# Expert registers loaded amid the products, low halves on VectorE, and maxima turned first in the second attention

**Profile.** The page is one execution under the profiler, slowest core; times in us unless marked ns, Lnnn a source line. Parts: engine busy times, 40 slices in busy tenths (PEclk is TensorE's granted clock), DMA queues, the critical chain, the costliest instruction groups (busy, mean ns, idle before and its releaser), DMA issues. The chain is left out here.

```text
span 1727.9 us, 46320 instructions
## 1 busy us (share of the span) xinstructions
PE 1340.8 (78%) x16924; PEld 976.5 (57%) x16924; DVE 1341.1 (78%) x2820; ACT 1191.0 (69%) x2029; POOL 942.5 (55%) x1132
## 2 busy tenths in 40 slices
PE   1699999756676776774999999999868628888886
PEld 0577777524444444443666766676657516666664
DVE  7799999757888888885789999999778825555553
ACT  1799999788877787762788888888741115555553
POOL 1466555427777777783334343434214657776775
PEclk9999999979999999996999999999985569999999
DMA  9400000090000000000000000000001222222220
GB/s 314 126 4 4 4 3 4 3 285 1 1 1 1 1 1 1 1 1 18 2 3 3 3 3 22 21 24 18 3 1 57 91 79 77 77 79 80 80 54 20
DMA packets 64218, 67.88 MB, mean 39 GB/s; under 512 B 14091, under 2 KB 59663, under 8 KB 64016
## 3 DMA queue, kind: packets, MB, share of 16 engines
q1 hardware_dynamic: 54208, 47.96, 9.4%
q0 software_dynamic: 7440, 17.06, 2.8%
q10 hardware_dynamic: 2368, 0.02, 0.1%
HBM read 35.14 MB, written 32.88 MB: 39 GB/s over the span
## 5 line engine op out<-in xcount | busy, mean ns | idle before, releaser
L775 ACT ACTIVATE a_exp<-a_score_t 128x1024 f32<-128x1024 f32 x256 | 263.5, 1029 | 37.0 <-PE a_score_t L566 36.1
L1160 POOL TENSOR_TENSOR b_hidden<-b_hidden,b_shifted 128x508 f32<-128x508 f32 x128 | 161.6, 1262 | 119.9 <-DVE b_hidden L1010 119.9
L840 POOL TENSOR_TENSOR a_split<-ctx,a_split 128x256 f16<-128x256 f32 x64 | 42.9, 670 | 271.1 <-ACT a_split L794 271.1
L1167 POOL TENSOR_TENSOR b_hidden<-b_hidden,b_scales 128x512 f32<-128x512 f32 x128 | 168.1, 1317 | 2.3 <-ACT b_scales L1142 2.3
L941 PE MATMUL b_hid<-b_x_turned,w1t 128*128 128x512 f16 x512 | 139.7, 398 | 26.4 <-DVE b_hidden L1010 23.1
L697 DVE TENSOR_REDUCE a_neg_max<-a_score 128x8 f16<-128x1024 f32 x128 | 156.0, 1219 | 1.8 <-PE a_score L551 1.2
L694 DVE TENSOR_REDUCE a_maxes<-a_score 128x8 f32<-128x1024 f32 x128 | 155.5, 1215 | 0.2
L1346 PE MATMUL e_bank<-e_wt,e_turned 128*128 x1092 | 150.1, 279 | 0.1
L1010 DVE SCALAR_TENSOR_TENSOR b_hidden<-b_hid,taps,b_hidden 128x508 f32<-128x508 f32 x128 | 94.8, 741 | 53.6 <-ACT b_shifted L1122 53.6
L806 ACT ACTIVATE a_k_turned<-a_turn 128x1024 f16<-128x1024 f16 x128 | 130.8, 1022 | 5.6 <-PE a_turn L601 5.6
L963 PE MATMUL b_peaks<-ident,b_hidden 128*128 128x128 f32 x512 | 85.3, 292 | 56.8 <-ACT b_hidden L1102 48.4
(11 more groups left out here) (250 smaller groups left out, 3962.4 us busy)
## 6 DMA issues: line engine op xcount, KB each, us to landing
e_rows<-blank SPq DMA_DIRECT2D x1, 12012.0 KB, 38.7
e_page<-e_rows SPq DMA_DIRECT2D x91, 132.0 KB, 2.1
x<-in_x SPq DMA_DIRECT2D x3, 2048.0 KB, 18.5
ctx<-in_ctx SPq DMA_DIRECT2D x1, 4096.0 KB, 26.9
a_q_turned<-a_neg_max_t SPq DMA_DIRECT2D x256, 2.0 KB
ctx<-in_ctx SPq DMA_DIRECT2D x1, 3072.0 KB, 16.4
a_exp<-in_L_ffn_w SPq DMA_DIRECT2D x2, 1024.0 KB, 9.2
x<-in_x SPq DMA_DIRECT2D x1, 1536.0 KB, 16.1
```

The source lines that it names most:

```text
L775: nc.scalar.activation(exp32[:, u % 2, 2 * p:2 * p + 2, :], score_t[:, :].rearrange("p (g n) -> p g n", g=2), ACT.Exp, scale=DH ** -0.5 / ...
L1160: nc.gpsimd.tensor_tensor(dst, dst, shifted[:, c % 2, :].rearrange("p (t k) -> p t k", k=P)[:, :, 0:P - 1], ALU.add).then_inc(conv_ok, 1)
L1167: nc.gpsimd.tensor_tensor(h, h, scales[:, (u - back) % 2, :], ALU.mult).then_inc(mult_ok, 1)
```

**Timings so far.**

| what | value |
|---|---|
| median of three runs | 1731.82 us |
| profiled execution, its own time | 1729.68 us |
| span of its profile | 1727.9 us |
| TensorE matmul busy | 1340.8 us (78%) |
| VectorE busy | 1341.1 us (78%) |
| ScalarE busy | 1191.0 us (69%) |
| GpSimd busy | 942.5 us (55%) |

**Computes.**

```python
def _L1_xattn_ref(q, k, v, Wq, Wk, Wv):        # 16 heads of 16
    qp, kp, vp = relu(q @ Wq.T), relu(k @ Wk.T), relu(v @ Wv.T)
    A = softmax(NORM * einsum('bqhd,bkhd->bhqk', qh, kh))
    return einsum('bhqk,bkhd->bqhd', A, vh)

def _L1_ffn_ref(hidden_states, ...):           # 8 experts, 2 for each token
    topk_idx, topk_weight = _gate(xf, gate_weight, e_score_correction_bias)
    for e in range(E):
        combine_w = jnp.where(topk_idx == e, topk_weight, 0.0).sum(-1)
        g = xf @ gate_proj[e].T
        u = xf @ up_proj[e].T
        y = y + combine_w[:, None] * ((silu(g) * u) @ down_proj[e].T)
...
x = x + tanh(g_xattn[0]) * _L0_xattn_ref(_layernorm(x), ctx, ctx)
x = x + tanh(g_ffn[0]) * _L0_ffn_ref(_layernorm(x), ...)
x = x + tanh(g_xattn[1]) * _L1_xattn_ref(_layernorm(x), ctx, ctx, Wq, Wk, Wv)
x = x + tanh(g_ffn[1]) * _L1_ffn_ref(_layernorm(x), ...)
```

**Patch.** There are three edits. TensorE loads the two expert numbers of page s+1 within the first products of page s-1, one behind the first four products and one behind the next four; those of pages 0 and 1 are loaded ahead of the loop. VectorE makes the tokens' low half in place of GpSimd, between the addition of the input and the activation. In the second attention TensorE turns the maxima before the first half of the scores in place of behind it; VectorE takes the layer norm's statistics right after the copy of the maxima, one step later than before.

```diff
--- before.py
+++ after.py
@@ -352,7 +352,7 @@
     L = layer
     scale = WS if layer else 1.0
     TL, SL, EL, VL = (n + L for n in (1, 2, 3, 4)) if layer else (1, 2, 3, 5)
-    FL, STATS = VL + 1, VL + (2 if layer else 3)
+    FL, STATS = VL + 1, VL + 3
     last_lag = STATS
     moved = MOVED[layer]
     unit = scale * scale if layer else -1.0
@@ -642,12 +642,12 @@
                     if run_exps and not layer:
                         reach(pe, q_copied, min(i - TL, TILES))
                         turn_maxima(i - EL, uE)
-                    if run_scores:
-                        do_scores(i - SL, uS, 0)
                     if run_exps and layer:
                         if inside(i - 2, TILES):
                             reach(pe, ql_ok, i - 1)
                         turn_maxima(i - EL, uE)
+                    if run_scores:
+                        do_scores(i - SL, uS, 0)
                     if run_project:
                         turn_split(i - 1, (u - 1) % UNROLL)
                     scores_t_pass(0)
@@ -720,6 +720,8 @@
                     if run_exps:
                         reach(dve, m_turn, i - (EL - 1))
                         nc.vector.tensor_copy(neg_max_t[:, uE % 2, :], neg_turned).then_inc(m_copied, 1)
+                    if layer and inside(i - STATS, TILES):
+                        take_stats(i - STATS)
                     if run_project:
                         reach(dve, s_turn, i)
                         reach(dve, kv_proj, i - 2)
@@ -755,8 +757,6 @@
                                                        in1=k_stack[:, (u - 1) % 2, :, 0, :], op0=ALU.max, op1=ALU.subtract).then_inc(kl_ok, 1)
                     if not layer and run_fin:
                         divide(i - FL, uF)
-                    if layer and inside(i - STATS, TILES):
-                        take_stats(i - STATS)
 
                 if layer:
                     write_steps(step, UNROLL, TILES, last_lag)
@@ -1337,10 +1337,18 @@
                                                        m.ident16[:, :])
                     last.then_inc(in_turn, 1)
 
-                def first_products(g, chosen):
+                def load_experts_of(g, k):
+                    if k == 0:
+                        pe.wait_ge(page_in[g % PR], 16 * (g // PR + 1))
+                    at = page[0:1, g % PR, FIRST + k:FIRST + k + 1].bitcast(I32)
+                    chosen.setdefault(g, []).append(pe.value_load(at, min_val=0, max_val=(EXPERTS - 1) * D))
+
+                def first_products(g, chosen, ahead):
                     pe.wait_ge(in_copied, g + 1)
                     reach(pe, acts_ok, g - 1)
                     for n, (part, wpart) in enumerate(terms):
+                        if n and ahead is not None:
+                            load_experts_of(ahead, n - 1)
                         for d in range(DC):
                             for k in range(TOP):
                                 last = nc.tensor.matmul(both_ps[g % 2][:, k * D:(k + 1) * D], turned[:, g % 2, part, d, :],
@@ -1369,14 +1377,15 @@
                     last.then_inc(down_ok, 1)
 
                 chosen = {}
+                for k in range(TOP):
+                    load_experts_of(0, k)
+                for k in range(TOP):
+                    load_experts_of(1, k)
                 for s in range(PAGES + 3):
                     if inside(s, PAGES):
-                        pe.wait_ge(page_in[s % PR], 16 * (s // PR + 1))
-                        chosen[s] = [pe.value_load(page[0:1, s % PR, FIRST + k:FIRST + k + 1].bitcast(I32), min_val=0, max_val=(EXPERTS - 1) * D)
-                                     for k in range(TOP)]
                         turn_tokens(s)
                     if inside(s - 1, PAGES):
-                        first_products(s - 1, chosen[s - 1])
+                        first_products(s - 1, chosen[s - 1], s + 1 if inside(s + 1, PAGES) else None)
                     if inside(s - 3, PAGES):
                         second_products(s - 3, chosen[s - 3])
                     if inside(s - 2, PAGES):
@@ -1566,7 +1575,12 @@
                     nc.vector.scalar_tensor_tensor(out=x, in0=out_ps[g % 2][:, 0:D], scalar=res_gate[:, 0:1], in1=x,
                                                    op0=ALU.mult, op1=ALU.add).then_inc(sum_ok, 1)
 
+                def low(g):
+                    dve.wait_ge(high_ok, g + 1)
+                    nc.vector.tensor_tensor(parts[:, g % 2, 1, :], centred[:, g % 2, :], parts[:, g % 2, 0, :], ALU.subtract).then_inc(low_ok, 1)
+
                 centre(0)
+                low(0)
                 for s in range(PAGES + 4):
                     if inside(s, PAGES):
                         copy_tokens(s)
@@ -1574,6 +1588,8 @@
                         centre(s + 1)
                     if inside(s - 4, PAGES):
                         add_input(s - 4)
+                    if inside(s + 1, PAGES):
+                        low(s + 1)
                     if inside(s - 1, PAGES):
                         activate(s - 1)
...
@@ -1684,10 +1700,6 @@
                         nc.gpsimd.indirect_dma_start(rows_in, bass.IndirectOffsetOnAxis(ap=index[:, t:t + 1], axis=0), m.rows_sb[:, t, :], None,
                                                      bounds_check=PAGES * P - 1, oob_is_err=False).then_inc(scattered, 16)
 
-                def low(g):
-                    pool.wait_ge(high_ok, g + 1)
-                    nc.gpsimd.tensor_tensor(parts[:, g % 2, 1, :], centred[:, g % 2, :], parts[:, g % 2, 0, :], ALU.subtract).then_inc(low_ok, 1)
-
                 def low_acts(g):
                     pool.wait_ge(ahigh_ok, g + 1)
                     nc.gpsimd.tensor_tensor(a_parts[:, g % 2, 1, :], acts[:, g % 2, :, :].rearrange("p k i -> p (k i)"), a_parts[:, g % 2, 0, :],
@@ -1699,12 +1711,9 @@
                     nc.gpsimd.indirect_dma_start(out_rows, bass.IndirectOffsetOnAxis(ap=page[:, s, TOKEN:TOKEN + 1].bitcast(U32), axis=0),
                                                  page[:, s, 0:D], None, bounds_check=TILES * P - 1, oob_is_err=False).then_inc(stored[s], 16)
 
-                low(0)
                 for s in range(PAGES + 4):
                     if inside(s - 2, PAGES):
                         low_acts(s - 2)
-                    if inside(s + 1, PAGES):
-                        low(s + 1)
                     if inside(s - 4, PAGES):
                         scatter(s - 4)
```

**After the run.** Run time stayed within half a per cent, down by 0.45%.

| | before | after |
|---|---|---|
| median, 20 runs each | 1728.66 us (1724.36 to 1734.45) | 1723.28 us (1715.65 to 1727.43) |
| ratio, with its 95% interval | | 0.9955 (0.9944 to 0.9967) |
| span of the profile | 1727.9 us | 1720.3 us |
| second attention, first to last turn of the split | 416.5 us | 407.6 us |
| pages, first to last turn of the tokens | 298.5 us | 300.0 us |

The kernel became 0.45% faster: 5.4 us by the two medians, 7.8 us by the ratio, not the 23 and 1 us of the forecast. The last two lines of the table are differences of two times from the trace: an instruction's rows give the start of its first and its last execution. They say at once that the pages, where the gain was expected, gave nothing, and that the second attention gave all of it.

What follows compares the result with a forecast made beforehand. In the last stage TensorE, pausing 0.65 us per page for two register loads, was taken to set the page, with no wait on another engine. Sum: 1731.8 - 23 (pages) - 1 (second attention) = 1708 us, range 1674 to 1733.

Steps and rivals of the forecast that it cites:

- The pages' 23 us: Last stage: expert loads moved behind the first two groups of four products gain 0.25 us per page over 91 pages.
- the cover: First products of a page: about 0.4 us of queued products hides part of each register load of roughly 0.45 us.
- no cover gives none: Pages: if queued products hide nothing of the moved loads, the gain is zero; full cover would give 59 us.
- half cover: Pages: each moved load shows some 0.2 of roughly 0.45 us, leaving 0.4 of the 0.65 us pause; 23 us gained.
- The low half on VectorE: Pages: adds about 0.4 us to VectorE's 1.9 us, in a gap waiting for silu; takes nothing from the bound.
- 1 us was counted: Second attention: maxima turned before the scores; their transfer starts about 0.3 us earlier, which rarely matters; 1 us gained.
- the right loop: Second attention: TensorE's turn of the split, VectorE's copy (waiting 0.34 us for it), row maximum, back to the scores.
- theory M: Follow-up theory, second attention: changing array shape between groups costs about 0.15 us against 0.06 to 0.09; new order saves one.
- The slower outcome, 1754 us: Pages: loads drain TensorE twice amid the products, 0.45 us each against 0.65 for both; 23 us more; slower 0.11.

**Why the prediction was wrong.**

**The pages' 23 us were not there.** The forecast said: the 0.65 us pause of TensorE per page is the two register loads; amid the products each shows only 0.2 of about 0.45 us, because queued products cover the rest; so 0.25 us per page are won. The first half was right, the pause is the loads'. The step that failed is the cover. It assumes that TensorE's stream of instructions has slack that a better place can use; that the sequencer is a few matmuls ahead and that each load shows 0.2 us was the author's estimate. The runs show no such slack: the stream itself bounded the page. Besides 26 matmuls with their weight loads, the rows of a page have two reads (297 ns each), a check of each (151 and 18 ns) and register operations for addresses (8 fused ones of 46 ns in the first products, 4 of 32 ns in the second). Moving a load within such a stream took nothing from it. With the loads moved alone the pages took 300.6 us in place of 298.5, and the kernel 1.0017 (1.0002 to 1.0033) of its time. The pause itself only moved: between the turn of the activations and the turn of the tokens TensorE won 0.74 us per page, and amid the first products it lost 0.76 us. A third load per page, put behind the second products, cost 57.4 us, 0.63 us per page, which is a load's whole time. And with the check left out of the loads of the new kernel, that is with a shorter stream and everything else as it was, the pages fell from 300.0 to 256.8 us. The forecast had named this outcome ("no cover gives none") and held it less likely than half cover.

**A load was mis-sized too.** It was put at about 0.45 us, while the two together were seen as a pause of 0.65 us. No row or run shows 0.45 us: a load takes 0.64 us by its rows, and a third one cost 0.63 us per page. Of two loads, some 1.28 us, only 0.65 were visible as a pause, since the first read began at 1484.8 us, with TensorE's matmuls running to 1485.51: they were already partly covered in their old place. The rows of a page before had the hint: a pause of 0.65 us with "issue" as its cause and no wait on an engine, and in it the rows of the load's line, from 1484.8 to 1486.0 us.

**The low half on VectorE was rightly put at nothing.** Alone it gave 1.0008 (0.9993 to 1.0023). It is not worthless in every kernel: with the checks out of the kernel before, TensorE waited for GpSimd's low half, and moving it to VectorE took the pages from 288.1 to 253.6 us. With the checks in, the pages took 298.4 us with it and 298.5 without.

**The second attention gave about 8 us, where 1 us was counted.** This is the main cause of the measured gain: with its edit alone the kernel ran at 0.9952 (0.9935 to 0.9970) of before, and the stretch from the first to the last turn of the split fell from 416.5 to 408.0 us. Six traces with the old attention have 414.5 to 416.5 us, so this gain is 6.5 to 8.5 us. With the order of TensorE's groups changed and the statistics left in their place, all of it was there: 0.9938 (0.9916 to 0.9959), 408.0 us. The forecast had the right loop (turn of the split, VectorE's copy, maximum, scores), and said that the order of maxima and scores leaves the split's turn where it is, since both stand ahead of it. That counted the groups and not the changes between them. The values' products (128*32 of the array in the trace) and the maxima's turn (128*16) behave as one shape: from the values' start to the next group's start it takes 0.90 us where that group is the narrow turn, and 1.01 us where it is the wide turn or the scores. In the old order the scores (64*128) stood between them, which by theory M makes three changes from the values to the split's turn (128*128); side by side, there are two. A step's way from the values' start to the split's turn fell from 1.50 to 1.38 us, and 64 steps of 0.12 us are 8 us. With the maxima's turn padded to the full shape the old order gained (410.0 us) and the new one lost its gain (414.7 us), which an earlier transfer of the maxima doesn't explain. From the start of the maxima's turn, a single matmul, to the next group's start it is about 0.15 us where the shape changes and 0.07 us where it doesn't. What TensorE does in that time, no trace shows.

**What was dismissed.** The slower outcome, 1754 us, had each load show for 0.45 us amid the products, against 0.65 us for both before, 0.25 us more per page. The loads did show there, as 0.76 us per page, but what they took in their old place, measured in the same way, was 0.74 us: the stream was as long as before, and the kernel with the loads moved alone lost about 3 us, not 23.

**What to carry to other kernels.**

When an engine pauses on "issue" and no other engine is waited for, list what its sequencer runs, with durations. The list alone doesn't prove a bound: here the register work adds up to 1.4 us of a page's 3.3, and no record says what the 26 matmuls and their weight loads take of the stream. What showed the bound was to move one such instruction (nothing changed), to add one (its full time) and to take one out (43.2 us). Here a shorter stream helped, and a new order of it didn't (300.6 us of pages against 298.5). Shorter meant to leave out bounds checks on numbers that the kernel made itself (41 us in the kernel after, but only 9 in the kernel before, where the chain over VectorE, ScalarE and GpSimd's low half then set the page) and to fill both registers with one load; together with four weight tensors this gave 1664.4 us, 3.8% less than before. When small matmuls stand between groups that use the array in different shapes, put them beside the group of their own shape (here 128*16 behind 128*32, 0.9938 of the time), or pad them to the shape of their neighbour (0.9984, with an interval from 0.9970 to 0.9998).

**What the runs showed of the hardware.**

- A read of one number from a page into a TensorE register takes 297 ns, and one that fills two registers 532 ns: the second number costs 235 ns, so a shared read saves 62 ns and the gaps.
- The bounds check of such a load (0.15 and 0.02 us of records) took more with its gaps: without it the pages of the kernel after were 43.2 us shorter, 0.24 us for each of the 182 loads.
- VectorE's centring of 128x256 float32 took between 0.40 and 1.19 us, and the longer GpSimd's instructions ran beside it, the longer it took (0.28 us of them with 0.40, 1.00 us with 1.19); that the one causes the other wasn't tried. Taking the checks out of the kernel before brought this up, and with the waits on GpSimd's low half it cost the kernel before most of what its missing checks would have given (288.1 us of pages, and 253.6 with the low half on VectorE).
